# Two edits to a twelve-stage decoder kernel: the loads of the attention strips, and the order of two small jobs in each slot of a feed-forward pipeline

## The chip, the cores and the metric

The kernel runs on one core of a Trainium2 chip. A core has TensorE (PE in the profile, with PEld for its weight loads), VectorE (DVE), ScalarE (ACT), GpSimd (POOL) and SyncE (SP), each with its own in-order instruction stream; they meet through semaphores. The metric is the device time of one execution in microseconds: 2727.01 us before the change, the median of three runs (2725.75 to 2728.04).

## The reference, cut to what matters

The program is a decoder of four layers, each with self attention, cross attention and a feed-forward part, over `x` of 4 sequences by 256 tokens by 128 features and a context of 4 by 512 by 128. After each part comes `x = _layernorm(x + part(x))`. Five of the twelve parts are touched.

Four are softmax attentions with small heads: `l0_attn`, `l1_attn`, `l2_attn` and `l3_xattn`. The last reads:

```python
q = (queries @ Wq.T).reshape(N, -1, H, D)          # N = 4, H = 16, D = 8
energy = jnp.einsum('nqhd,nkhd->nhqk', q, k)
attn = jax.nn.softmax(energy / jnp.sqrt(jnp.float32(E)), axis=3)
out = jnp.einsum('nhql,nlhd->nqhd', attn, v).reshape(N, -1, H * D)
```

The others differ in masks, biases and, for `l1_attn`, 32 half heads of 4 features.

The fifth, `l1_ffn`, is itself a six-layer transformer with 16 heads of 64 features and a local window, followed in each layer by a gated feed-forward step:

```python
q, k = l2norm(q) * qs, l2norm(k) * ksc             # then rotary tables
sim = jnp.einsum('bhwie,bhwje->bhwij', bq, bk2) * QK_SCALE
attn = jax.nn.softmax(jnp.where(mask, -big, sim), -1)
x = attn_out @ Wo + x
a, gate = jnp.split(layernorm(shift(x)) @ W1 + b1, 2, -1)
x = (a * gelu(gate)) @ W2 + b2 + x
```

## The kernel before, in words

The stages run one after the other, each as one block with an instruction list per engine. No scheduler is at work: the order on each engine is the order in which the code writes it.

**Strip attentions** (`Strips`, L194, and the functions after it). The four attentions put the heads of one group into four strips of 32 partitions, so that four small matmuls sit side by side in the array. `h.q` and `h.k` are laid out as `[P, G, B, tokens]`: group, then sequence. Projections come out as `q1` and `k1`, one pair of sequences in one tile row, and `strips_load` (L274) spreads them with DMAs into partitions `at` to `at + hd` of the strips at = 0, 32, 64 and 96. `hd` is 8, in `l1_attn` 4. SP loads pair 0 (sequences 0 and 1). ACT loads pair 1, after it has computed `q1` and `k1` of that pair and filled the pad rows, and before its own attention work (`strips_act`, L435), which starts with the exponentials. A load waits for pads, q and k together and then issues sequence by sequence: four DMAs for q, four for k, and again four and four. Each sequence has a semaphore `heads_in[b]`, and PE waits for it in `scores_free` (L322) before the first scores of that sequence. PE works in slots; in slot t it computes the scores of group t, and from slot 4 (`LAG`) also the transposed scores of group t - 4, which need the row maxima that `strips_shift` (L288) sends from SP by DMA into the strips. Those first slots also hold the projections of pair 1 (`early`).

**The feed-forward stage** (`l1_ffn_layers`, L3158). Twenty-four units (6 layers by 4 sequences) pass through a software pipeline. Four tables, one per engine (L3149 to L3155), give the work of one unit's time in order; `l1_ffn_run` (L3241) plays each table 28 times, with the inner rounds in a loop of 4 units per turn. A unit's time has eight slots, S0 to S7, one per pair of heads. A name such as `T6'` is job T, item 6, of the unit one earlier. Some jobs have a lead, so that `t0` works for the next unit. The jobs that matter here are:

- `S` (L3502): scores. `max` on DVE (L3345), `X` on ACT (L3433, exponentials, four pieces) and `s` on POOL (L3283, scaling) follow.
- `T` (L3516): PE transposes the weights of an item, in the slot two after its scores. `c` (ACT, L3442) copies the result out of PSUM to `pT`. `V` (PE, L3537) multiplies it with the values and waits for that copy.
- `t` (L3485): PE transposes a piece of normalised q or k for a later unit. It waits for POOL's `qk` and for `att` (DVE, L3360) of an earlier item, which frees its PSUM bank. `e` (ACT, L3421) copies its result to `qT` or `kT`.
- `p` (L3464): a projection. `y1`, `mean`, `var`, `spread`, `gate`, `value` and `y2` (L3552 to L3607) are the feed-forward matmuls, one or two per slot, and S6 has none of them.

In the trace T is L3534, t is L3498, c is L3445, e is L3424 and the first piece of V is L3544.

Of the kernel before, what the change touches and what calls it, by code (L numbers as in the profile page):

```python
# [193 lines left out]
class Strips:  # L194
# [636 lines left out]
def l3_xattn(nc, chip):  # L831

    with ExitStack() as ctx:
# [2919 lines left out]
```

## Time and profile before

| what | value |
|---|---|
| median of three runs | 2727.01 us |
| the profiled execution, its own time | 2725.75 us |
| its span, first to last instruction | 2723.9 us |
| mean granted TensorE clock | 0.926 |
| PE busy | 2409.4 us (88%) |
| PEld busy | 1423.7 us (52%) |
| DVE busy | 1616.5 us (59%) |
| ACT busy | 1235.0 us (45%) |
| POOL busy | 1033.6 us (38%) |

The page cuts the span into 40 slices of 68 us. The feed-forward stage runs from 752 to about 1870 us and fills slices 13 to 27: PE's digit is 9 there, DVE's 7 or 8, POOL's 7 or 8, and the granted clock 9, which means 90% or more. The four strip attentions lie at 26 to 170, 489 to 690, 1924 to 2035 and 2289 to 2480 us. Busy time of PE is modelled for the ends of matmuls, so a busy PE is not one at its peak. A row of the timeline has the start in us, the duration in us, the engine, the line, the operation, output and inputs, the shape, the count of merged instructions, and in brackets the idle time before and what ended it.

### The profile page before, as it was taken

The numbers are of one execution on the slowest core, as the hardware profiler recorded it, in microseconds if no ns is written. First come the engines' busy times: TensorE is split into PE (matmuls) and PEld (weight loads), VectorE is DVE, ScalarE is ACT, GpSimd is POOL, SyncE is SP. The second block draws the span as 40 slices with busy tenths as digits, with TensorE's granted clock in tenths as the row PEclk, the third lists the DMA queues.
The fourth block names the chain that finished last, engine by engine and source line by source line (L and its number), as shares of the span: only waits on it lengthen the run. The fifth ranks groups of instructions, "written<-read, shape, count | busy, mean of one in ns | idle before, by whom it ended". The sixth has DMA issues, their size and how long they took to land. (4 is left out here: it accounts for less than half of the span.)

```text
span 2723.9 us, 46399 instructions
## 1 busy us (share of the span) xinstructions
PE 2409.4 (88%) x16011; PEld 1423.7 (52%) x16011; DVE 1616.5 (59%) x3815; ACT 1235.0 (45%) x3220; POOL 1033.6 (38%) x901
## 2 busy tenths in 40 slices
PE   5989998699679999999999999998698996996998
PEld 2446666355435555565656556565356443554443
DVE  3544544475378887888788878885463213573233
ACT  1324452155246666666666666665151111362221
POOL 2010000101188877777777878774100002000000
PEclk7989998798789999999999999999796897797999
DMA  1110000000010000000000000000000000000010
GB/s 59 25 27 1 1 1 1 16 3 2 13 39 5 21 17 14 13 17 25 9 10 25 9 14 21 14 4 1 16 3 16 23 23 12 13 2 24 23 35 19
DMA packets 45344, 41.97 MB, mean 15 GB/s; under 512 B 7421, under 2 KB 35749, under 8 KB 45108
## 3 DMA queue, kind: packets, MB, share of 16 engines
q1 hardware_dynamic: 42612, 36.59, 4.6%
q10 hardware_dynamic: 2496, 2.36, 0.4%
q8 instruction: 133, 2.18, 0.3%
q14 instruction: 103, 0.84, 0.1%
HBM read 33.36 MB, written 0.52 MB: 12 GB/s over the span
## 5 line engine op out<-in xcount | busy, mean ns | idle before, releaser
L3286 POOL TENSOR_TENSOR l1fb_p<-l1fb_p,l1fb_rden 128x640 f32<-128x640 f32 x192 | 240.4, 1252 | 218.6 <-DVE l1fb_rden L3353 218.6
L3278 POOL TENSOR_TENSOR l1fb_rinv<-l1fb_ssq,neghalf 128x8 f32<-128x8 f32 x192 | 319.1, 1662 | 8.5 <-DVE l1fb_ssq L3343 8.4
L3482 PE MATMUL ps<-l1fb_wqkv,l1fb_xs 128*128 128x512 f32 x576 | 298.3, 628 | 9.1 <-DVE l1fb_xs L3309 4.3
L3438 ACT ACTIVATE l1fb_p<-ps,l1fb_shift 128x128 f32<-128x128 f32 (+1 forms) x768 | 282.6, 392 | 0.3
L3280 POOL TENSOR_TENSOR l1fb_qk<-l1fb_qk,l1fb_rinv 128x512 f32<-128x512 f32 x192 | 206.6, 1076 | 15.0
L3445 ACT ACTIVATE l1fb_pT<-ps 128x512 f32<-128x512 f32 x192 | 114.7, 597 | 191.8 <-PE ps L3534 191.8
L3419 ACT ACTIVATE l1fb_sq<-ps 128x512 f32<-128x512 f32 x192 | 114.9, 598 | 169.8 <-PE ps L3482 166.0
L3348 DVE TENSOR_REDUCE l1fb_shift<-ps 128x4 f32<-128x640 f32 x192 | 157.1, 818 | 50.9 <-PE ps L3512 48.9
L3438 ACT ACTIVATION_READ_ACCUMULATOR l1fb_p<-ps,l1fb_shift 128x1 f32 x768 | 168.2, 219 | 0.0
L3534 PE MATMUL ps<-ident,l1fb_p 128*128 128x128 f32 x768 | 125.8, 286 | 41.0 <-ACT l1fb_g L3454 28.6
L3512 PE MATMUL ps<-l1fb_kT,l1fb_qT 64*128 64x128 f32 (+1 forms) x1536 | 147.3, 310 | 0.0
L3336 DVE TENSOR_TENSOR l1fb_r<-ps,l1fb_turn_tab 128x256 f32<-128x256 f32 x384 | 143.1, 414 | 0.0
L3482 PEld LDWEIGHTS ps<-l1fb_wqkv,l1fb_xs 128*128 128x128 f32 x576 | 96.8, 191 | 86.5 <-issue 69.9
L3333 DVE TENSOR_TENSOR l1fb_qk<-ps,l1fb_turn_tab 128x512 f32<-128x512 f32 x192 | 131.8, 687 | 12.1 <-ACT l1fb_sq L3419 9.5
L3338 DVE TENSOR_REDUCE l1fb_ssq<-l1fb_sq 128x8 f32<-128x512 f32 x192 | 129.7, 675 | 0.0
L3512 PEld LDWEIGHTS ps<-l1fb_kT,l1fb_qT 64*128 64x128 f32 x1536 | 100.8, 186 | 50.9 <-issue 50.9
L3498 PE MATMUL ps<-ident,l1fb_qk 128*128 128x128 f32 x768 | 117.1, 275 | 8.7 <-POOL l1fb_qk L3280 6.6
L3276 POOL TENSOR_TENSOR l1fb_qk<-l1fb_qk,l1fb_r 128x512 f32<-128x512 f32 x96 | 121.9, 1269 | 0.0
L3534 PEld LDWEIGHTS ps<-ident,l1fb_p 128*128 128x128 f32 x768 | 80.4, 141 | 77.1 <-ACT l1fb_g L3454 29.9
L2900 DVE TENSOR_TENSOR l3f_mid<-ps,l3f_act 128x512 f32<-128x512 f32 x64 | 44.3, 692 | 125.8 <-PE ps L2968 105.6
L475 DVE TENSOR_REDUCE l3x_nm<-ps 128x1 f32<-128x512 f32 x128 | 82.7, 687 | 58.5 <-PE ps L356 58.3
L447 ACT ACTIVATE l1a_e<-ps 128x512 f32<-128x512 f32 x128 | 69.6, 594 | 95.3 <-PE ps L368 95.2
(708 smaller groups left out, 5425.6 us busy)
## 6 DMA issues: line engine op xcount, KB each, us to landing
l1fb_wqkv<-in_L_ffn_Wqkv SPq DMA_DIRECT2D x24, 256.0 KB, 2.7
l3f_w<-in_L_ffn_W SPq DMA_DIRECT2D x21, 256.0 KB, 3.1
l2f_w<-in_L_ffn_W SPq DMA_DIRECT2D x16, 256.0 KB, 3.1
l1fb_wqkv<-in_L_ffn_Wqkv SPq DMA_DIRECT2D x6, 512.0 KB, 4.1
l1fb_wo<-in_L_ffn_Wo SPq DMA_DIRECT2D x6, 512.0 KB, 4.3
l1fb_w<-in_L_ffn_W SPq DMA_DIRECT2D x6, 341.0 KB, 2.9
l1fb_w<-in_L_ffn_W SPq DMA_DIRECT2D x6, 128.0 KB
x_tok<-in_x SPq DMA_DIRECT2D x1, 512.0 KB
```

Of the source, the lines that this page charges most:

```text
L3276: nc.gpsimd.tensor_tensor(w.qk[:, u, :], w.qk[:, u, :], w.r2[:, 1, :], ALU.add).then_inc(*w.unit_norm.end(f"add{u}"))
L3278: nc.gpsimd.tensor_tensor(w.rinv[:, u, :], w.ssq[:, u, :], chip.neghalf[:, 0:8], ALU.pow).then_inc(*w.unit_norm.end(f"rinv{u}"))
L3280: nc.gpsimd.tensor_tensor(heads(w.qk[:, u, :]), heads(w.qk[:, u, :]), w.rinv[:, u, :].unsqueeze(2).to_broadcast([P, 8, FFN_DH]), ALU.mult) ...
L3286: nc.gpsimd.tensor_tensor(p, p, w.rden[:, c, :, :].rearrange("p j q -> p (j q)").unsqueeze(2).to_broadcast([P, 2 * QT, SEEN]), ALU.mult)\
L3333: nc.vector.tensor_tensor(r1, src, tab(0, slice(0, DH)), ALU.mult)
L3336: last = nc.vector.tensor_tensor(r2[:, :, o], src[:, :, other], tab(1, o), ALU.mult)
L3338: nc.vector.tensor_reduce(w.ssq[:, u, :], heads(w.sq[:, u % 2, :]), AX.X, ALU.add).then_inc(*w.rot.end(f"ssq{u}"))
L3348: nc.vector.tensor_reduce(w.shift[:, c, :, :], ps[:, bank:bank + 2, 0:2 * SEEN].rearrange("p j (q n) -> p j q n", n=SEEN), AX.X, ALU.max, ...
L3438: last = nc.scalar.activation(w.p[:, c % 4, j, q, 0:hi - lo], ps[:, SCORE_BANK(c) + j, lo:hi], ACT.Exp, bias=w.shift[:, c, j, q:q + 1], ac ...
L3482: nc.tensor.matmul(ps[:, PROJ_BANK(u), :], w.xs[:, x.odd, q * P:(q + 1) * P], w.wqkv[:, col:col + 512], start=True, stop=True)\
L3512: last = nc.tensor.matmul(ps[:, bank + j, at:at + n], w.qT[rows, x.odd, c, q * P:(q + 1) * P], w.kT[rows, x.odd, c, key:key + n], start=Fa ...
L3534: last = nc.tensor.transpose(ps[:, ITEM_BANK(c), at:at + P], w.p[:, c % 4, j, q, q * EDGE:q * EDGE + P], chip.ident[:, :])
```

## The change

Two things change, and they don't touch each other.

**Loads.** `strips_load` issues one DMA per strip for both sequences of a pair: 4 for q and 4 for k in place of 16, each with rows of twice the length. The q loads no longer wait for k. `heads_in` counts per pair, so the first scores wait for the loads of both sequences. All loads are on SP: those of pair 1 move from ACT, where they stood ahead of the exponentials, to SP, where they stand ahead of the DMAs of `strips_shift`.

```diff
-        self.heads_in = [count(f"heads_in{b}", 16 * 2 * STRIPS) for b in range(B)]
+        self.heads_in = [count(f"heads_in{i}", 16 * 2 * STRIPS) for i in range(B // PAIR)]
...
-def strips_load(eng, h, i, q1, k1, q_ready, k_ready):
-
-    eng.wait_ge(*h.padded_q.of(i))
-    eng.wait_ge(*q_ready)
-    eng.wait_ge(*h.padded_k.of(i))
-    eng.wait_ge(*k_ready)
-    for n in range(PAIR):
-        b = PAIR * i + n
-        for at in range(0, P, STRIP):
-            eng.dma_start(h.q[at:at + h.hd, :, b, :], q1[at:at + STRIP, i, n * S:(n + 1) * S]).then_inc(*h.heads_in[b].landed())
-        for at in range(0, P, STRIP):
-            eng.dma_start(h.k[at:at + h.hd, :, b, :], k1[at:at + STRIP, i, n * h.NK:(n + 1) * h.NK]).then_inc(*h.heads_in[b].landed())
+def strips_load(sp, h, i, q1, k1, q_ready, k_ready):
+
+
+    pair = slice(PAIR * i, PAIR * i + PAIR)
+    sp.wait_ge(*h.padded_q.of(i))
+    sp.wait_ge(*q_ready)
+    for at in range(0, P, STRIP):
+        sp.dma_start(h.q[at:at + h.hd, :, pair, :].rearrange("d g b n -> d g (b n)"), q1[at:at + STRIP, i, :]).then_inc(*h.heads_in[i].landed())
+    sp.wait_ge(*h.padded_k.of(i))
+    sp.wait_ge(*k_ready)
+    for at in range(0, P, STRIP):
+        sp.dma_start(h.k[at:at + h.hd, :, pair, :].rearrange("d g b n -> d g (b n)"), k1[at:at + STRIP, i, :]).then_inc(*h.heads_in[i].landed())
...
-        if i == 0 and u == 0 and g == 0:
-            eng.wait_ge(*h.heads_in[b].of(0))
+        if i == 0 and u == 0 and g == 0 and b % PAIR == 0:
+            eng.wait_ge(*h.heads_in[b // PAIR].of(0))
...
             strips_load(sp, h, 0, q1, k1, act.done("q0"), dve.done("k0"))
+            strips_load(sp, h, 1, q1, k1, act.done("q1"), act.done("k1"))
...
             strips_pad_keys(nc, chip, h, 1)
-            strips_load(eng, h, 1, q1, k1, act.done("q1"), act.done("k1"))
             strips_act(nc, eng, chip, h, attT)
```

The last two pieces are those of `l0_attn`; the three other attentions have the same two.

**Order in the feed-forward slots.** On PE t now stands ahead of T in every slot, and on ACT e ahead of c. One line of each table:

```diff
-PE_PLAN = """S0 T6' t4' gate01' V6' gate2'    S1 T7' t5' p0 value01' V7' value2' p1    S2 T0 t6' y2' V0 p2    S3 T1 t7' y1 V1 p3
+PE_PLAN = """S0 t4' T6' gate01' V6' gate2'    S1 t5' T7' p0 value01' V7' value2' p1    S2 t6' T0 y2' V0 p2    S3 t7' T1 y1 V1 p3
...
-ACT_PLAN = """c6' e4' X0 gelu0' gelu1' gelu2'    c7' e5' q0 X1 q1    c0 e6' X2 q2    c1 e7' X3 q3
+ACT_PLAN = """e4' c6' X0 gelu0' gelu1' gelu2'    e5' c7' q0 X1 q1    e6' c0 X2 q2    e7' c1 X3 q3
```

On PE, in one of the slots of the feed-forward stage, what stands between the scores (L3512) and the values (L3544) changes as follows (`l1fb_p` are the weights that T turns, `l1fb_qk` is what t turns):

```order
 L3512 MATMUL ps<-l1fb_kT,l1fb_qT 128x160 x2
-L3534 MATMUL ps<-ident,l1fb_p 128x128 x4
-L3498 MATMUL ps<-ident,l1fb_qk 128x128 x4
+L3498 MATMUL ps<-ident,l1fb_qk 128x128 x4
+L3534 MATMUL ps<-ident,l1fb_p 128x128 x4
 L3544 MATMUL ps<-l1fb_pT,l1fb_v 64x128 x2
```

T has moved behind t's four matmuls and now stands directly ahead of V.

On ACT in the same stage, before the change (`l1fb_pT` is written by c, `l1fb_kT` by e, L3438 are the exponentials X, L3419 is the square q):

```order
L3419 ACTIVATE l1fb_sq<-ps 128x512
L3445 ACTIVATE l1fb_pT<-ps 128x512
L3424 ACTIVATE l1fb_kT<-ps 128x512
L3438 ACTIVATE l1fb_p,l1fb_den<-ps,l1fb_shift 128x128
L3438 ACTIVATE l1fb_p,l1fb_den<-ps,l1fb_shift 128x160
```

and after it:

```order
L3419 ACTIVATE l1fb_sq<-ps 128x512
L3424 ACTIVATE l1fb_kT<-ps 128x512
L3445 ACTIVATE l1fb_pT<-ps 128x512
L3438 ACTIVATE l1fb_p,l1fb_den<-ps,l1fb_shift 128x128
L3438 ACTIVATE l1fb_p,l1fb_den<-ps,l1fb_shift 128x160
```

The copy for V has moved from first to second; the exponentials stay behind both.

On SP, at the start of the attention of layer 1, before (`x4` is one DMA for each strip, the shape is that of its destination):

```order
L283 DMA l1a_q<-l1a_q 4x8x256 x4
L285 DMA l1a_k<-l1a_k 4x8x256 x4
L283 DMA l1a_q<-l1a_q 4x8x256 x4
L285 DMA l1a_k<-l1a_k 4x8x256 x4
L295 DMA l1a_q<-l1a_shift 4x2x256 x16
```

and after:

```order
L281 DMA l1a_q<-l1a_q 4x8x512 x4
L285 DMA l1a_k<-l1a_k 4x8x512 x4
L281 DMA l1a_q<-l1a_q 4x8x512 x4
L285 DMA l1a_k<-l1a_k 4x8x512 x4
L295 DMA l1a_q<-l1a_shift 4x2x256 x16
```

Before, the sixteen DMAs are pair 0 alone; after, the first eight are pair 0 and the next eight pair 1, which has left ACT.

## Rows read from the trace of the kernel before

**Rows 1.** Windows, one unit: us, busy of PE, PEld, DVE, ACT, POOL, PEclk, DMA, GB/s.
```profile
1263.90:1310.50 46.60, 44.40 (x308) 28.13 (x307) 38.85 (x98) 31.29 (x97) 37.09 (x30) 1.00 0.10 30
```
**Rows 2.** Waits in 840 to 1840 us: total, times, longest.
```profile
PEld ps L3544 <- ACT l1fb_pT L3445: 25.7, 64, 0.6
...
PEld ps L3534 <- DVE l1fb_g L3400: 16.6, 20, 0.8
```
**Rows 3.** Timeline of slot S6 of a unit: T, t, c, e, V.
```profile
1227.27 0.42 PEld L3534 LDWEIGHTS ps<-ident,l1fb_p 128*128 128x128 f32 x4 [0.17 <-issue]
...
1227.66 0.47 PEld L3498 LDWEIGHTS ps<-ident,l1fb_qk 128*128 128x128 f32 x4
...
1227.96 0.60 ACT L3445 ACTIVATE l1fb_pT<-ps 128x512 f32<-128x512 f32 x1 [0.88 <-PE ps L3534]
...
1228.46 0.59 ACT L3424 ACTIVATE l1fb_kT<-ps 128x512 f32<-128x512 f32 x1
...
1228.67 0.23 PEld L3544 LDWEIGHTS ps<-l1fb_pT,l1fb_v 128*64 128x64 f32 x4 [0.54 <-ACT l1fb_pT L3445]
```
**Rows 4.** Timeline, slot S4: e and V.
```profile
1217.93 0.59 ACT L3424 ACTIVATE l1fb_qT<-ps 128x512 f32<-128x512 f32 x1
...
1218.20 0.20 PEld L3544 LDWEIGHTS ps<-l1fb_pT,l1fb_v 128*64 128x64 f32 x4 [0.33 <-ACT l1fb_pT L3445]
```
**Rows 5.** Timeline, slot S5: e and V.
```profile
1223.24 0.59 ACT L3424 ACTIVATE l1fb_qT<-ps 128x512 f32<-128x512 f32 x1
...
1223.42 0.20 PEld L3544 LDWEIGHTS ps<-l1fb_pT,l1fb_v 128*64 128x64 f32 x4
```
**Rows 6.** Timeline, slot S2: DVE's att7', then t6' on PE.
```profile
1203.90 0.39 DVE L3362 COPY l1fb_attT<-ps 128x256 f32<-128x256 f32 x1
...
1204.34 0.46 PEld L3498 LDWEIGHTS ps<-ident,l1fb_qk 128*128 128x128 f32 x4
```
**Rows 7.** Timeline, slot S1: DVE's att6', then T7' on PE.
```profile
1291.86 0.39 DVE L3362 COPY l1fb_attT<-ps 128x256 f32<-128x256 f32 x1
...
1292.38 0.42 PEld L3534 LDWEIGHTS ps<-ident,l1fb_p 128*128 128x128 f32 x4 [1.49 <-ACT l1fb_g L3454]
```
**Rows 8.** Timeline, slot S3: DVE's att0, then T1 on PE.
```profile
1208.92 0.39 DVE L3362 COPY l1fb_attT<-ps 128x256 f32<-128x256 f32 x1
1209.27 0.42 PEld L3534 LDWEIGHTS ps<-ident,l1fb_p 128*128 128x128 f32 x4 [0.17 <-issue]
```
**Rows 9.** Timeline, attention of layer 1: q ready, SP's first DMAs, PE's start.
```profile
498.26 0.69 DVE L1164 TENSOR_TENSOR l1a_q<-l1a_cosine,l1a_sine 128x512 f32<-128x512 f32 x1
...
501.10 2.69 SPq L283 DMA_DIRECT2D l1a_q<-l1a_q  x4
...
510.55 1.01 PE L414 MATMUL ps<-ident_b 128*128 128x512 bf16 x2 [10.01 <-DMA l1a_k<-l1a_k]
```
**Rows 10.** DMA view, 501 to 516 us, in 40 slices of 0.375 us.
```profile
GB/s 0 0 0 19 68 30 57 41 33 38 46 27 30 25 44 55 36 38 46 46 63 57 55 49 44 52 52 57 55 57 41 49 33 33 19 3 0 0 0 0
DMA packets 576, 0.52 MB, mean 35 GB/s; under 512 B 64, under 2 KB 576, under 8 KB 576
```
**Rows 11.** DMA view, 2295 to 2312 us, in 40 slices of 0.425 us.
```profile
GB/s 0 0 0 67 10 77 0 77 39 58 0 149 10 145 72 72 77 77 46 51 55 84 10 77 58 96 111 39 92 53 77 77 10 5 0 0 0 0 0 0
```
**Rows 12.** Timeline: PE's start in the cross attention of layer 3.
```profile
2305.10 1.01 PE L414 MATMUL ps<-ident_b 128*128 128x512 bf16 x2 [8.39 <-DMA l3x_k<-l3x_k]
```
**Rows 13.** Timeline: PE's start in the attention of layer 0, and ACT's first exponentials.
```profile
51.68 1.01 PE L342 MATMUL ps<-l0a_mq,ident_b 128*128 128x512 bf16 x2 [7.17 <-DMA l0a_k<-l0a_k]
...
79.04 1.09 ACT L447 ACTIVATE l0a_e<-ps 128x512 f32<-128x512 f32 x2 [12.16 <-issue]
```
**Rows 14.** Timeline: the attention of layer 2, where the exponentials begin.
```profile
1967.84 1.28 ACT L447 ACT_TABLE_LOAD   x1 [11.62 <-issue]
...
1969.78 0.79 PE L368 MATMUL ps<-l2a_q,l2a_k 32*128 32x256 f32 x1 [3.15 <-ACT l2a_e L447]
```
**Rows 15.** Windows: the first 5.3 us after that wait.
```profile
1969.70:1975.00 5.30, 5.22 (x38) 2.71 (x38) 2.24 (x4) 2.30 (x6) 0.00 (x0) 0.50 0.01 2
```

More of the change, by code:

```diff
@@ L852, in _ @@
             strips_load(sp, h, 0, q1, k1, act.done("q0"), dve.done("k1"))
+            strips_load(sp, h, 1, q1, k1, act.done("q1"), act.done("k3"))
             strips_shift(sp, h)
@@ L877, in _ @@
             strips_pad_keys(nc, chip, h, 1)
-            strips_load(eng, h, 1, q1, k1, act.done("q1"), act.done("k3"))
             strips_act(nc, eng, chip, h, attT)
@@ L974, in _ @@
             strips_load(sp, h, 0, q1, k1, act.done("q1_0"), dve.done("k1_0"))
+            strips_load(sp, h, 1, q1, k1, act.done("q1_1"), act.done("k1_1"))
             strips_shift(sp, h)
@@ L1000, in _ @@
             strips_pad_keys(nc, chip, h, 1)
-            strips_load(eng, h, 1, q1, k1, act.done("q1_1"), act.done("k1_1"))
             strips_act(nc, eng, chip, h)
@@ L1111, in _ @@
             strips_load(sp, h, 0, q1, k1, dve.done("q0"), dve.done("k0"))
+            strips_load(sp, h, 1, q1, k1, dve.done("q1"), dve.done("k1"))
             strips_shift(sp, h)
@@ L1138, in _ @@
             strips_pad_keys(nc, chip, h, 1)
-            strips_load(eng, h, 1, q1, k1, dve.done("q1"), dve.done("k1"))
             strips_act(nc, eng, chip, h, attT)
@@ L3141 @@
 EDGES = slice(P - EDGE, P)
-PE_PLAN = """S0 T6' t4' gate01' V6' gate2'    S1 T7' t5' p0 value01' V7' value2' p1    S2 T0 t6' y2' V0 p2    S3 T1 t7' y1 V1 p3
-             S4 T2 t0 mean V2 p8 p4           S5 T3 t1 var V3 p9 p5                    S6 T4 t2 V4 p10 p6     S7 T5 t3 spread V5 p11 p7""".split()
+PE_PLAN = """S0 t4' T6' gate01' V6' gate2'    S1 t5' T7' p0 value01' V7' value2' p1    S2 t6' T0 y2' V0 p2    S3 t7' T1 y1 V1 p3
+             S4 t0 T2 mean V2 p8 p4           S5 t1 T3 var V3 p9 p5                    S6 t2 T4 V4 p10 p6     S7 t3 T5 spread V5 p11 p7""".split()
 DVE_PLAN = """inv7' att5' max0 edge6' r7' tab    inv0 att6' max1 edge7' g0' g1' r0 g2'  inv1 att7' max2 edge0 x2' r1  inv2 att0 max3 edge1 r2 x1
               inv3 att1 max4 edge2 centre r3     inv4 att2 max5 edge3 vareps r4          inv5 att3 max6 edge4 diag xs r5  inv6 att4 max7 edge5 xn r6""".split()
-ACT_PLAN = """c6' e4' X0 gelu0' gelu1' gelu2'    c7' e5' q0 X1 q1    c0 e6' X2 q2    c1 e7' X3 q3
-              c2 e0 X4 v8 q4    c3 e1 X5 v9 q5    c4 e2 X6 v10 q6    c5 e3 X7 v11 q7""".split()
+ACT_PLAN = """e4' c6' X0 gelu0' gelu1' gelu2'    e5' c7' q0 X1 q1    e6' c0 X2 q2    e7' c1 X3 q3
+              e0 c2 X4 v8 q4    e1 c3 X5 v9 q5    e2 c4 X6 v10 q6    e3 c5 X7 v11 q7""".split()
 POOL_PLAN = """s7' n6'    s0 n7'    s1 n0    s2 n1    s3 n2    s4 n3 root    s5 n4    s6 n5""".split()
```

## The prediction

> **What bounds the kernel now.** I read the page first, then windows, waits and timelines of the stages that the change touches. The largest stage that it touches is the feed-forward pipeline. One unit there takes 46.6 us [rows 1]. PE is busy for 44.4 of it, at the full granted clock (1.00), while DVE has 38.9, ACT 31.3 and POOL 37.1. So PE sets the pace, and a pause added to PE in a slot is paid in full unless PE would have paused there anyway. The waits of the stage [rows 2] say where it pauses: behind the gelus in S1 (1.49 us, [rows 7]), behind DVE's g2 in S2 (20 times, 16.6 us, 0.83 us each), and a little before V, 64 times, behind the copy c. That last one is what the new order touches.
>
> **The order in S4 to S7.** The timeline of S6 [rows 3] is to be read as two short chains. T's weights are loaded at 1227.27, t's at 1227.66. The copy c starts at 1227.96 and ends at 1228.56; e starts at 1228.46 and ends at 1229.05. V's first weight load comes at 1228.67, 0.11 us after c has ended. t's 0.39 us of PE time lie beside c. Now exchange the two. t and T are both four transposes of the same size, and c and e are both copies of 128x512 that last 0.60 and 0.59 us, so each takes the other's place: e runs where c ran, and c where e ran. c ends at 1229.05, and V can't start before 1229.15 (I take 0.10 us for the handover). V is 0.48 us later, and nothing covers it, since after the scores only T, t and a short feed-forward matmul stand ahead of V.
>
> The same reading in the other slots: in S4, e ends at 1218.52 and V started at 1218.20 [rows 4], so V comes at 1218.62, 0.42 later. In S5, e ends at 1223.83 and V started at 1223.42 [rows 5], 0.51 later. S7 repeats S4 (a single 256-column matmul stands there, `spread` in place of `mean`), 0.42. One unit: 0.42 + 0.51 + 0.48 + 0.42 = 1.83 us. The exponentials X stand behind both copies in either order, so their chain doesn't move, and no other wait of PE in these slots is long enough to swallow the 0.5 us. S4 to S7 hold a t in 23 units (the last unit has no next one): 23 x 1.83 = 42.1 us.
>
> **The order in S0 to S3.** Here long feed-forward matmuls or existing waits lie ahead of V, and c is covered. What counts is whether t can start where it now stands.
> - S1: T7' waits for the gelus until 1292.38 [rows 7], and att6', which t5' needs, ends at 1292.25. So t5' fits into the wait, and what follows T7' comes 0.39 us sooner.
> - S2: T0 waits for g2, which DVE finishes just before att7'. att7' ends at 1204.29 and t6' starts at 1204.34 [rows 6], so t6' can't go earlier than it did. T0 now follows it, and `y2` and V come 0.39 us later. S1 and S2 cancel.
> - S3: t7' needs att0, which ends at 1209.31; T1 had started at 1209.27 [rows 8]. t7' starts at about 1209.36 and pushes the slot by 0.09 us: 23 x 0.09 = 2.1 us.
> - S0: I take it as even. t4' there waits for att5' as t6' does for att7', and the 0.42 us by which S7 is later gives DVE that time.
> - The pipeline's start, before any feed-forward matmul is in the slots, has some three more slots of the kind of S6: 3 x 0.48 = 1.4 us.
>
> Feed-forward stage: 42.1 + 2.1 + 1.4 = **+45.6 us**. Bounds: if the 0.5 us were half absorbed, +23; if S0 lost the 0.39 too and S1 didn't gain, 45.6 + 23 x 0.78 = +64.
>
> **The loads before the first scores.** Before, PE started after 8 of 16 DMAs, with half of the bytes; now it needs all bytes, in 8 DMAs. Which of the two counts is read from the rates.
> - Layer 1: q is ready at 498.95, but SP waited for k and began at 501.10; PE began at 510.55 [rows 9]. Traffic runs from 502.1 to 514.4 [rows 10], 0.52 MB in 12.3 us, at an even 30 to 60 GB/s, longer than SP needs to issue it: here bytes bind. If issue alone bound, PE would start up to 2.15 us sooner, by q's head start. If bytes bind, all is landed at 514.4 - 2.15 = 512.3 and PE starts then or up to 0.9 us later (an estimate), +1.7 to +2.6. I take +2.0, by the nearer row.
> - Layer 3: traffic runs from 2296.3 to 2309.4 [rows 11], bursts reach 149 GB/s and the mean of the busy part is 60. PE began at 2305.10 [rows 12]. q and k are ready together, so no head start. Between 0 (issue) and 2309.4 + 0.9 - 2305.1 = +5.2 (bytes at that mean); I take +3.
> - Layers 0 and 2: half the bytes of layer 3's k. At 60 GB/s, 0.52 MB take 8.7 us; that is from some 1.1 us before the old start, and puts PE's start within -1.1 to +1.4 of 51.68 [rows 13]. I take +0.5 each.
>
> One more weighing of layer 1 against layer 3. The even 30 to 60 GB/s of layer 1 stands beside bursts of 149 in layer 3 [rows 10, 11], and `hd` is 4 partitions per strip there and 8 here. The Trainium skill, in "SBUF — State Buffer", section "Door 1: The DMA port swizzle", has partitions 0 to 3 and 32 to 35 on one port of sixteen, and bandwidth going by the ports reached, so that a 4-partition strip reaches one port and doubled bytes take doubled time. By its 435 GB/s over 16 ports, an estimate, layer 1's start would come 1.6 us later, and layers 0 and 2 about 0.3.
>
> **What leaving ACT gives back.** In layer 2, ACT was busy issuing until 1967.84, then loaded a table for 1.28 us, and PE stood 3.15 us for the exponentials [rows 14]. With the issue on SP, table and all are done while PE still computes scores. The 5.3 us after that wait ran at a granted clock of 0.50, 1.2 GHz [rows 15]; without the wait some of that stays at 2.4 GHz. Between -3.15 and -3.15 - 2.7 (half of the 5.3 us); I take -4.5. In layer 0, the exponentials also began behind the issue, at 79.04 [rows 13], but without a table load and with PE partly held by DVE there: between 0 and half of layer 2's wait, -1.6; I take -0.6. In layers 1 and 3 they waited for PE, not for the issue: 0. SP's later DMAs, `strips_shift` and layer 0's weights, stand behind pair 1's loads now. In layers 0, 2 and 3 those are issued before the first shift is due; in layer 1 they are too, but share its queue. I take 0, with up to +1 us.
>
> Attentions: 2.0 + 3.0 + 0.5 + 0.5 - 4.5 - 0.6 = **+0.9 us**, with ends near -8 and +9.
>
> **Sum.** 45.6 + 0.9 = +46.5 us on the profiled execution, whose own time is 2725.75: 2772.3. The median of the three runs is 1.26 above that execution, so 2773.5.
>
> **Rivals.**
> - *Faster: t fills the waits, and c never held V.* V's 64 pauses of 25.7 us in all are 0.4 us each [rows 2], and in S5 V has none at all [rows 5], so the copy might be incidental. Then the reorder costs nothing in S4 to S7, and t5' and t6' lie in the waits of S1 and S2: 0.39 x 2 x 22 = 17 us gained, about 5 more if loads are bound by issue: 2705. For it: S1, where att6' comes in time. Against: c's end and V's start lie 0.11 us apart in S6 [rows 3], and att7' in S2 [rows 6]. It decides if V's start doesn't move relative to the scores.
> - *No change.* V's delay is covered, because S's next pause or the loop hides it, and the attentions cancel. PE's 44.4 busy of 46.6 speaks against it. 2727 within 5.
> - *Half of it.* DVE or POOL, at 38.9 and 37.1 of 46.6, use the later V to hand over sooner, and S1 and S0 give back about 1 us per unit: +23, 2750.
> - *A lower clock.* The added 0.5 us pauses drop the granted clock for a part of the stage. After 3.15 us of waiting the clock was 0.50 [rows 15]; after the 1.49 and 0.83 us of S1 and S2 the unit's mean stays 1.00 [rows 1]. For a tenth of the stage's 24 x 46.6 = 1118 us at half clock: +112, 2885.
>
> **How the numbers follow.** My forecast, 2773.5, gets 78 in 100, with 2760 to 2788 as its own range. Half of it 9, the lower clock 4, faster 5, no change 4. Within 0.2% (5.5 us, about what a measurement of this kernel can tell) I count the last alone. The range from 2750 to 2788 holds the forecast and most of the half case. Slower: 0.78 + 0.09 + 0.04 = 0.91; same 0.04; faster 0.05.
>
> **What would show it.** In the changed profile: c starts right behind e in S4 to S7, and V's first weight load comes some 0.1 us after c has ended; V's wait for `l1fb_pT` grows from 25.7 us to about 70 or more; the unit takes 48.5 us; T0 in S2 no longer waits for g2, while t6' waits for att7'; PE's first matmul in layer 1 comes about 2 us later after q is ready than its old distance less the head start; the 3.15 us wait in layer 2 is gone. The prediction is wrong if the units stay at 46.6 us, if ACT takes c ahead of e in effect, or if the stage's mean clock leaves 1.00.

## The result and the profile after

| | before | after |
|---|---|---|
| median of the runs | 2726.95 us (2725.75 to 2728.04, 4 runs) | 2771.18 us (2769.55 to 2774.01, 4 runs) |
| ratio of the runs | | 1.0164, 95% interval 1.0149 to 1.0179 |
| span of the profiled execution | 2723.9 us | 2770.1 us |
| mean granted clock | 0.926 | 0.93 |
| PE busy | 2409.4 us | 2399.0 us |

The kernel is 1.6% slower, 44 us, and the forecast of 2773.5 is 2.3 us off. The total came out better than its terms, as the stages show. The stages are read from the profiled executions, which took 2725.75 and 2771.96 us, 46.2 apart. A stage's length is taken here from PE's first instruction in it to PE's first instruction in the next:

| stage | before | after | difference | predicted |
|---|---|---|---|---|
| attention, layer 0 | 156.1 | 158.5 | +2.4 | -0.1 |
| attention, layer 1 | 216.2 | 223.1 | +7.0 | +2.0 |
| cross attention and entry to the feed-forward part, layer 1 | 47.0 | 49.3 | +2.3 | 0 |
| feed-forward pipeline, layer 1 | 1158.3 | 1200.2 | +41.8 | +45.6 |
| attention, layer 2 | 111.7 | 109.3 | -2.5 | -4.0 |
| cross attention, layer 2 | 60.5 | 56.3 | -4.2 | 0 |
| cross attention, layer 3 | 206.2 | 206.9 | +0.7 | +3.0 |

**The pipeline.** A window over one unit in the middle of the stage, of the changed kernel, answers to [rows 1] (us, then busy of PE, PEld, DVE, ACT, POOL, then PEclk, DMA, GB/s):

```profile
1306.77:1354.93 48.16, 44.76 (x307) 28.10 (x306) 37.93 (x98) 31.31 (x98) 37.10 (x30) 1.00 0.07 23
```

The unit is 1.56 us longer, the work on PE is the same (0.4 us more by the model of its ends), and the clock is still 1.00: the rest is waiting. The waits of the changed kernel from 840 to 1840 us, in answer to [rows 2] (total, times, longest):

```profile
PEld ps L3544 <- ACT l1fb_pT L3445: 66.9, 104, 1.0
PEld ps L3498 <- DVE l1fb_attT L3362: 42.0, 70, 1.2
...
PEld ps L3534 <- ACT l1fb_g L3454: 15.9, 20, 1.0
```

V's wait for the copy grew from 25.7 to 66.9 us. t now waits for `att`, and T in S2 no longer for DVE's g2: that row is gone. T's wait for the gelus in S1, 29.9 us before, is 15.9, since t fills part of it. Slot S6 of the changed kernel, in answer to [rows 3]:

```profile
1308.26 0.42 PEld L3498 LDWEIGHTS ps<-ident,l1fb_qk 128*128 128x128 f32 x4 [0.17 <-DVE l1fb_attT L3362]
...
1308.65 0.47 PEld L3534 LDWEIGHTS ps<-ident,l1fb_p 128*128 128x128 f32 x4
...
1308.95 0.60 ACT L3424 ACTIVATE l1fb_kT<-ps 128x512 f32<-128x512 f32 x1 [0.88 <-PE ps L3498]
...
1309.45 0.59 ACT L3445 ACTIVATE l1fb_pT<-ps 128x512 f32<-128x512 f32 x1
...
1310.09 0.20 PEld L3544 LDWEIGHTS ps<-l1fb_pT,l1fb_v 128*64 128x64 f32 x4 [0.98 <-ACT l1fb_pT L3445]
```

The picture is the predicted one: e lies where c lay, c behind it. V starts 0.05 us after c has ended (1310.04); it waited 0.98 us, where it had waited 0.54.

**Layer 1's attention.** SP's issue of the loads, PE's first matmul, then the first shift DMA and the matmul that waits for it, of the changed kernel, in answer to [rows 9]:

```profile
500.57 2.68 SPq L281 DMA_DIRECT2D l1a_q<-l1a_q  x4
503.38 2.63 SPq L285 DMA_DIRECT2D l1a_k<-l1a_k  x4
518.99 1.01 PE L414 MATMUL ps<-ident_b 128*128 128x512 bf16 x2 [16.91 <-DMA l1a_k<-l1a_k]
...
540.14 15.76 SPq L295 DMA_DIRECT2D l1a_q<-l1a_shift  x2
549.59 0.76 PE L368 MATMUL ps<-l1a_q,l1a_k 32*128 32x256 f32 x1 [6.65 <-DMA l1a_q<-l1a_shift]
```

All eight DMAs of pair 0 are issued by 506.0, in 5.4 us where the sixteen took twice as long, yet PE waits 16.91 us and not 10.01. The DMA view of the changed kernel from 499 to 524 us, in slices of 0.625 us, answers to [rows 10]:

```profile
GB/s 0 0 0 0 33 72 30 29 26 26 26 29 46 30 23 29 26 30 39 43 26 26 29 33 52 46 26 26 16 20 0 0 0 0 0 0 0 0 0 0
DMA packets 288, 0.52 MB, mean 21 GB/s; under 512 B 32, under 2 KB 32, under 8 KB 288
```

The same 0.52 MB take 26 slices, 16.3 us, where they took 12.3. Sixteen of the 26 stand at 23 to 30 GB/s. And it happens twice: pair 1's loads are as slow, and the first shift DMA, issued at 540.14, takes 9.45 us until PE goes on. Before, it was issued at 531.77 and PE went on at 536.34, after a wait of 1.76 us.

**The other starts.** PE's first matmul in the attentions of layers 0 and 2 and in layer 3's cross attention, of the changed kernel:

```profile
54.89 1.01 PE L342 MATMUL ps<-l0a_mq,ident_b 128*128 128x512 bf16 x2 [8.72 <-DMA l0a_k<-l0a_k]
...
1996.17 1.01 PE L414 MATMUL ps<-ident_b 128*128 128x512 bf16 x2 [9.19 <-DMA l2a_k<-l2a_k]
...
2356.54 1.01 PE L414 MATMUL ps<-ident_b 128*128 128x512 bf16 x2 [13.96 <-DMA l3x_k<-l3x_k]
```

The waits were 7.17 [rows 13], 7.1 and 8.39 us [rows 12].

### The profile page after: what moved, and what is told of

Same layout as the page of the kernel before. It is cut to its first block and busy times, and to the rows that moved or that the text cites. A ratio compares the mean times of both kernels' runs of the same rounds, so it can differ in the third digit from the quotient of the medians.

```text
span 2770.1 us, 46327 instructions
## 1 busy us (share of the span) xinstructions
PE 2399.0 (87%) x16011; PEld 1416.2 (51%) x16011; DVE 1595.0 (58%) x3815; ACT 1233.6 (45%) x3220; POOL 1037.3 (37%) x901
## 5 line engine op out<-in xcount | busy, mean ns | idle before, releaser
L3438 ACT ACTIVATE l1fb_p<-ps,l1fb_shift 128x128 f32<-128x128 f32 (+1 forms) x768 | 282.7, 393 | 0.3
L3419 ACT ACTIVATE l1fb_sq<-ps 128x512 f32<-128x512 f32 x192 | 114.9, 599 | 173.5 <-PE ps L3482 163.0
L3438 ACT ACTIVATION_READ_ACCUMULATOR l1fb_p<-ps,l1fb_shift 128x1 f32 x768 | 169.0, 220 | 0.0
L3498 PE MATMUL ps<-ident,l1fb_qk 128*128 128x128 f32 x768 | 126.8, 288 | 37.4 <-DVE l1fb_attT L3362 28.8
L3512 PE MATMUL ps<-l1fb_kT,l1fb_qT 64*128 64x128 f32 (+1 forms) x1536 | 147.6, 311 | 0.0
L3534 PE MATMUL ps<-ident,l1fb_p 128*128 128x128 f32 x768 | 117.0, 275 | 13.6 <-ACT l1fb_g L3454 13.2
L3512 PEld LDWEIGHTS ps<-l1fb_kT,l1fb_qT 64*128 64x128 f32 x1536 | 101.0, 187 | 50.9 <-issue 50.9
L3544 PE MATMUL ps<-l1fb_pT,l1fb_v 128*64 128x128 f32 x768 | 84.6, 299 | 45.7 <-ACT l1fb_pT L3445 45.7
L3498 PEld LDWEIGHTS ps<-ident,l1fb_qk 128*128 128x128 f32 x768 | 81.7, 142 | 76.7 <-DVE l1fb_attT L3362 42.2
```

Of the source, the lines that this page charges most:

```text
L3438: last = nc.scalar.activation(w.p[:, c % 4, j, q, 0:hi - lo], ps[:, SCORE_BANK(c) + j, lo:hi], ACT.Exp, bias=w.shift[:, c, j, q:q + 1], ac ...
L3498: last = nc.tensor.transpose(ps[:, TURN_BANK(n), c * S + q * P:c * S + (q + 1) * P], w.qk[:, even + q, at:at + P], chip.ident[:, :])
L3512: last = nc.tensor.matmul(ps[:, bank + j, at:at + n], w.qT[rows, x.odd, c, q * P:(q + 1) * P], w.kT[rows, x.odd, c, key:key + n], start=Fa ...
```

## The experiments

Beside each time stands the ratio to runs of the kernel before on the same chip, with its 95% interval. Where one run was made, there is no interval. "V" in the tables is the time from the end of the scores' weight loads to V's first one, the median over the units' slots.

**The order alone.** The two plan tables of the changed kernel, nothing else.

```diff
-PE_PLAN = """S0 T6' t4' ...
+PE_PLAN = """S0 t4' T6' ...
...
-ACT_PLAN = """c6' e4' X0 ...
+ACT_PLAN = """e4' c6' X0 ...
```

> The new order of the feed-forward slots alone, with the loads as before. My theory: the order costs the same with or without the new loads, 41.8 us, which is what the stage grew by between the two profiles (1158.3 to 1200.1 us); so +42, 2769. V's first weight load 2.00 us after the scores' end in S4 to S7, against 1.54 to 1.63. Rival: part of the stage's growth came from the loads (the granted clock carried over from the attentions); then under +38 here. Second rival: the order also cost time outside its stage, 46; then +46 here and nothing left for the loads.

Measured: 2764.5 us, 1.0127 (1.0109 to 1.0145), +36.3 by the medians. In the profiled execution, which at 2767.2 us was the slowest of its four, the stage grew by 40.8 us and no other changed by more than 0.5. So the order costs 41 us by the profiles and 36 by the medians, and where the difference lies no trace shows. The third clause of the expectation, +46, is out. The second, under +38, is met by the medians' figure, but the reason that it gave is not borne out: the stage alone grew by 40.8 us with the old loads and by 41.8 with the new, so the loads add next to nothing to what the order costs there.

**Which of the two exchanges costs.** First ACT's alone, then PE's alone.

```diff
 PE_PLAN = """S0 T6' t4' ...
-ACT_PLAN = """c6' e4' X0 ...
+ACT_PLAN = """e4' c6' X0 ...
```

> Only ACT's order changed, e ahead of c; PE keeps T ahead of t, the loads are as before. My theory: c is held by whatever stands ahead of it, on PE as on ACT. e must now wait for t, which ends 0.39 us after T; in S6 e starts at 1228.35 in place of 1228.46, c at 1228.86 in place of 1227.96, and V comes 0.85 to 0.9 us later. Four such slots and 23 units: 79 us, some 5 more in S0: +84, 2811. Rival: the order on ACT is free, because PE's own order alone decides: 0. Second rival: one copy of 0.50 us is put ahead of c and nothing more: 4 x 0.5 x 23 = +46, 2773.

```diff
-PE_PLAN = """S0 T6' t4' ...
+PE_PLAN = """S0 t4' T6' ...
 ACT_PLAN = """c6' e4' X0 ...
```

> Only PE's order changed, t ahead of T; ACT keeps c ahead of e, the loads are as before. My theory: c starts as soon as T is done, 0.39 us later than before, so V is 0.38 us later in S4 to S7 and not 0.46: 4 x 0.38 x 23 = 35 us, with 2 in S3 and 1 at the start +38, 2765; of the 42 us of the whole order, four behind ACT's queue. Rival: the copy e ahead of c is what costs, and T's place on PE is covered: under +10. Second rival: e, now 0.4 us later than in the kernel before, holds up the exponentials behind it: over +46.

| | V in S4, S5, S6, S7 | S0 | S1 | one unit | whole |
|---|---|---|---|---|---|
| before | 1.63, 1.54, 1.57, 1.63 | 4.75 | 7.24 | 46.57 | |
| both exchanged | 2.00 in all four | 4.63 | 6.86 | 48.17 | 2764.5 |
| ACT alone | 2.44 in all four | 5.01 | 7.35 | 50.30 | 2814.6, 1.0309 (1.0290 to 1.0328) |
| PE alone | 1.95 in all four | 4.63 | 7.29 | 48.40 | 2776.2, 1.0172 (1.0154 to 1.0190) |

With ACT's order alone, e waits for t, and c behind it. The copies and V in S6 of that run:

```profile
1220.42 0.60 ACT L3424 ACTIVATE l1fb_kT<-ps 128x512 f32<-128x512 f32 x1 [1.31 <-PE ps L3498]
...
1220.91 0.59 ACT L3445 ACTIVATE l1fb_pT<-ps 128x512 f32<-128x512 f32 x1
...
1221.56 0.20 PEld L3544 LDWEIGHTS ps<-l1fb_pT,l1fb_v 128*64 128x64 f32 x4 [1.41 <-ACT l1fb_pT L3445]
```

V's wait is 1.41 us, and the slot 0.84 us longer, close to the 0.85 to 0.9 of the theory. This shows the chain: V waits for c, and c for T and for whatever stands ahead of it on ACT. "The order on ACT is free" is out. With PE's order alone the same rows are:

```profile
1248.50 0.60 ACT L3445 ACTIVATE l1fb_pT<-ps 128x512 f32<-128x512 f32 x1 [1.31 <-PE ps L3534]
1248.99 0.59 ACT L3424 ACTIVATE l1fb_kT<-ps 128x512 f32<-128x512 f32 x1
1249.15 0.20 PEld L3544 LDWEIGHTS ps<-l1fb_pT,l1fb_v 128*64 128x64 f32 x4 [0.92 <-ACT l1fb_pT L3445]
```

c starts as soon as T is done, and V is 0.05 us sooner than with both exchanged. So 0.32 to 0.41 us of each slot's 0.37 to 0.46 come from T's place on PE. But the whole is 12 us slower than with both exchanged, where I had expected it 4 faster; the second rival (exponentials held up behind the late copy) took it. The weights that T7' loads in S1, first with PE alone, then (from the run with the order alone) with both:

```profile
1316.46 0.42 PEld L3534 LDWEIGHTS ps<-ident,l1fb_p 128*128 128x128 f32 x4 [0.74 <-ACT l1fb_g L3454]
```

```profile
1314.35 0.42 PEld L3534 LDWEIGHTS ps<-ident,l1fb_p 128*128 128x128 f32 x4 [0.31 <-ACT l1fb_g L3454]
```

In S0, c6' waits for T6'; then come e4', the four exponentials, a table load and the gelus that T7' needs. With c ahead of e, all of that starts when T6' is done; with e ahead of c, the first copy is made during that wait. So ACT's exchange, which costs 0.05 us in four slots, returns 0.43 us in S1, 0.23 per unit on balance, 5.3 in 23 units. In the profiles the stage is 8.4 us longer with PE's order alone; most of the other 3 lie in the units at the turn of the loop, up to 51.84 us against 50.47, which I didn't take apart. The last 3 of the medians' 12 us are not in this stage of the two profiles, and their place stays open.

**The new order where it gains.** Only S1; the diff is cut to the jobs of that slot.

```diff
-PE_PLAN  ... S1 T7' t5' p0 ...
+PE_PLAN  ... S1 t5' T7' p0 ...
...
-ACT_PLAN ... c7' e5' q0 X1 q1 ...
+ACT_PLAN ... e5' c7' q0 X1 q1 ...
```

> The new order in slot S1 alone (t5' ahead of T7' on PE, e5' ahead of c7' on ACT), all other slots and the loads as before. My theory: t5' fits in the wait for the gelus, S1 gets 0.38 us shorter as in the changed kernel, and g2, which T0 of S2 waits for, comes 0.38 us sooner too, because the chain value01, g0, g1, r0, g2 starts behind T7' and t5': -0.38 x 22 = -8.5 us, 2718.5. Rival: T0's wait for g2 grows by what S1 gives (in the changed kernel S1 and S2 cancel): 0. Second rival: t5' isn't ready in the wait of most units and pushes T7': +5.

Measured: 2722.3 us, 0.9980 (0.9969 to 0.9992), stage -5.2. Of the four units of a turn of the loop, two take 46.13 to 46.15 us, 0.43 less, so S1's gain passes through S2: the rival that T0 would take it is out. The size, 8.5 us, was not reached, for the other two don't have it: the one at the loop's turn takes 48.9 us (48.7 before), and the next 46.50. In that one DVE is late with att6', by the tables of the layer (first row), and t5' waits:

```profile
1288.85 1.02 DVE L3319 TENSOR_TENSOR l1fb_turn_tab<-l1f_xpos,l1f_spread 128x128 f32<-128x128 f32 x6
...
1290.44 0.42 PEld L3498 LDWEIGHTS ps<-ident,l1fb_qk 128*128 128x128 f32 x4 [1.41 <-DVE l1fb_attT L3362]
```

**Then the tables moved into a pause.** On top of the new order in S1, DVE's `tab` goes from S0 to S1.

```diff
-inv7' att5' max0 edge6' r7' tab    inv0 att6' max1 edge7' g0'
+inv7' att5' max0 edge6' r7'    inv0 att6' max1 edge7' tab g0'
```

> As the run with the new order in S1 alone, and DVE's tables of a new layer (L3319, 1.05 us, once in four units) moved from S0 to S1 behind edge7', where DVE waits 3.06 us for value01. In the unit with these tables att6' was late and t5' waited until 1.41 us after the scores (e4_s1_only). My theory: that unit now also gives 0.38 us, so 6 x 0.38 = -2.3 us against e4_s1_only, and all in all -8 against the kernel before in the stage. Rival: t5' isn't held by the tables: no change against e4_s1_only (-5.2 in the stage).

Measured: 2720.1 us, 0.9972 (0.9960 to 0.9983); against the run with S1's order alone, no difference that can be told (the stage is -2.3, with 2.6 us more in its first unit alone). S1 of that unit fell from 7.16 to 6.80 us as expected. But S6 rose from 5.28 to 5.63: t2 starts there 0.30 us later, and the profile names DVE's `att`. What was gained in one slot was given back five slots later, a step that I hadn't followed, and why DVE is late there I didn't look further into.

**T the other way.** In S4 to S7, T ahead of the scores. Two of the four slots:

```diff
-S4 T2 t0 mean V2 p8 p4      S5 T3 t1 var V3 p9 p5
+T2 S4 t0 mean V2 p8 p4      T3 S5 t1 var V3 p9 p5
```

> T goes the other way: in S4 to S7 it stands ahead of the scores of its slot (T2 S4 t0, T3 S5 t1, T4 S6 t2, T5 S7 t3); everything else as before. My theory: V is held by the chain T, c, and the earlier T runs, the more of c is covered; T is ready there (its weights were scaled by POOL one slot before), so V's wait for the copy goes: the slots fall from 5.31, 5.22, 5.28 and 5.31 us to about 5.0, 1.0 to 1.1 us per unit, x 23 = -24 us, 2704. Rival: T ahead of the scores puts off the scores, their maxima and exponentials by 0.39 us, and PE waits for those instead: 0 to +10. Second rival: c isn't what V waits for, and the place of T is indifferent: 0.

Measured: 2763.4 us, 1.0135 (1.0115 to 1.0154): 36 us slower where I expected 24 faster, and more than the rival allowed; a unit takes 48.11 us. Around S6 of that run: ACT's copy of a projection, T, then DVE's edge and the first V matmul.

```profile
1242.01 0.60 ACT L3430 ACTIVATE l1fb_v<-ps 128x512 f32<-128x512 f32 x1 [0.75 <-PE ps L3482]
...
1242.65 0.42 PEld L3534 LDWEIGHTS ps<-ident,l1fb_p 128*128 128x128 f32 x4 [0.66 <-ACT l1fb_v L3430]
...
1245.18 0.24 DVE L3358 STREAM_TRANSPOSE l1fb_pE<-l1fb_p 32x64 f32<-32x64 f32 x1
...
1245.57 0.44 PE L3544 MATMUL ps<-l1fb_pT,l1fb_v 128*64 128x128 f32 x4 [0.70 <-DVE l1fb_pE L3358]
```

Two things that I had not read. T4 also waits for `v9`, the copy that frees its PSUM bank, and that copy comes from the projection just ahead; the wait is 0.66 us, and 60 such waits take 39.4 us between 840 and 1840 us. And V waits for `edge` too, which on DVE stands behind the maxima of these same scores: scores, max, edge end 1.4 us after the scores' weight loads. V starts there at 1.50 us, against 1.54 to 1.63 in the kernel before. So c was nearly level with another chain, and the earlier T brought V forward by 0.04 to 0.13 us only.

**The loads alone.** All of the new loads, the old order.

> The new loads alone, with the order of the feed-forward slots as before. My theory, from the difference between the changed kernel and the one with only the order changed (2771.2 - 2764.5): +6.7, 2734, of which the attention of layer 1 has 7, that of layer 0 has 2.4, and that of layer 2 gives back 2.5. Rival, the prediction's own terms: +0.9, 2728. Second rival: the two edits work on each other through the granted clock, so the loads alone come out below 0.

Measured: 2733.8 us, 1.0019 (1.0008 to 1.0030). Attention of layer 1 +6.9, of layer 2 -1.3, layer 2's cross attention -4.0, layer 0 +2.2, the feed-forward pipeline +2.5. By the medians the two edits cost +36.3 and +5.6, together 41.9, against a measured 44.2 for both, which is within the scatter of the medians. The prediction's +0.9 for the loads was too low.

**Split: only moved, only merged.** First 16 DMAs per pair with rows of 1 KB, all on SP; then 8 merged ones per pair, with pair 1 on ACT. The first diff is against the kernel before, the second against the run with all of the new loads; `l0_attn` stands for the four.

```diff
             strips_load(sp, h, 0, q1, k1, act.done("q0"), dve.done("k0"))
+            strips_load(sp, h, 1, q1, k1, act.done("q1"), act.done("k1"))
...
-            strips_load(eng, h, 1, q1, k1, act.done("q1"), act.done("k1"))
```

> All loads on SP, but still 16 DMAs per pair with rows of 1 KB and a semaphore per sequence; feed-forward order as before. Theory A, the merged DMAs are slow and the queue is second: PE's first matmul of layer 1's attention keeps its 20.6 us behind the stage's first instruction (changed kernel 27.5), but the first shift DMA stands behind 16 issues of 0.67 us that begin near 525.9, so it lands near 541 in place of 536.3; that stage +1 to +3, layer 2's -2.5, the whole 2725 to 2728. Theory B, the queue alone is what makes it slow: the stage +7 as in the changed kernel.

```diff
-            strips_load(sp, h, 1, q1, k1, act.done("q1"), act.done("k1"))
...
             strips_pad_keys(nc, chip, h, 1)
+            strips_load(eng, h, 1, q1, k1, act.done("q1"), act.done("k1"))
```

> 4 and 4 merged DMAs with rows of 2 KB, but pair 1 stays on ACT; feed-forward order as before. Theory A: PE's first matmul in layer 1's attention comes 27 us after the stage's first instruction as in the changed kernel, the wait for the first shift goes back from 6.65 to 2 to 3 us since its queue is free, and the stage is +4 to +6; layer 2's attention keeps its 3 us wait for the exponentials, about 0. Theory B, the queue alone: the stage +0 to +1.

Only moved: 2741.4 us, 1.0049 (1.0032 to 1.0066), so worse than the whole set of new loads. Layer 0's attention +6.1, layer 1's +3.1, layer 2's +4.6, the feed-forward pipeline +4.0. Theory A's +1 to +3 in layer 1 was met within 0.1, and theory B's +7 is out; but the whole, 2725 to 2728, was missed, since I didn't foresee that layers 0 and 2 and the pipeline would be longer too. Layer 1 in this run:

```profile
537.12 2.63 SPq L285 DMA_DIRECT2D l1a_k<-l1a_k  x4
539.81 18.81 SPq L295 DMA_DIRECT2D l1a_q<-l1a_shift  x3
543.26 0.76 PE L368 MATMUL ps<-l1a_q,l1a_k 32*128 32x256 f32 x1 [5.43 <-DMA l1a_q<-l1a_shift]
```

The shift DMA goes out right behind the sixteenth load. That is a queue's wait. The wait for the shift is 4.2 us in layer 0 and 5.5 in layer 2 here, where the kernel before had none that shows.

Only merged: 2734.1 us (one run; before 2728.2). Layer 1 is +6.8, the same as with everything on SP, and so neither theory has it right:

```profile
533.97 2.63 ACTq L285 DMA_DIRECT2D l1a_k<-l1a_k  x4
...
539.89 22.50 SPq L295 DMA_DIRECT2D l1a_q<-l1a_shift  x3
548.89 0.76 PE L368 MATMUL ps<-l1a_q,l1a_k 32*128 32x256 f32 x1 [6.20 <-DMA l1a_q<-l1a_shift]
```

SP's queue holds nothing else here and the shift still takes 9.0 us (9.45 in the changed kernel). My expectation of 2 to 3 us for its wait was wrong: with merged loads the queue doesn't matter. Pair 1's DMAs were issued by 536.6; at the 16.3 us that pair 0's took, they drain at about 547, and the shift comes through then, whichever queue it is on. Where the two meet below the queues isn't shown by this run. In layer 2, PE's 3.15 us wait for the exponentials is gone although the loads stayed on ACT: half the issues is enough for that. The cross attention behind it is 4.1 us shorter, as with all of the new loads. The attention itself gives 1.4, which says little: in six kernels that left its loads as they were it came out between 1.3 us shorter and 1.8 longer.

**The order of the strips.** The new loads with neighbouring DMAs aimed at distant partitions, in the loop for q (shown) and in that for k.

```diff
-    for at in range(0, P, STRIP):
+    for at in (0, 64, 32, 96):
```

> The new loads with the strips taken in the order 0, 64, 32, 96; feed-forward order as before. Theory P: two neighbouring strips share one way into the memory (0 with 32, 64 with 96), so two DMAs in a row can't run side by side; alternated they can, traffic of 0.52 MB falls from 16 us to 10 to 12 and PE's first matmul in layer 1 comes 21 to 23 us after the stage's first instruction in place of 27.5. Theory R: a row of 2 KB is slow by itself, wherever it goes: 27 us, no change.

Layer 1 in this run, and then its DMA view from 498 to 518 us in slices of 0.5 us:

```profile
511.82 1.01 PE L414 MATMUL ps<-ident_b 128*128 128x512 bf16 x2 [12.22 <-DMA l1a_k<-l1a_k]
...
538.06 0.76 PE L368 MATMUL ps<-l1a_q,l1a_k 32*128 32x256 f32 x1 [1.86 <-DMA l1a_q<-l1a_shift]
```

```profile
GB/s 0 0 25 53 70 29 25 53 33 29 37 61 49 41 57 53 53 49 53 49 61 49 45 33 33 8 0 0 0 0 0 0 0 0 0 0 0 0 0 0
```

The same bytes in the same rows take 12 us and not 16.3, PE's first matmul comes 22.4 us after the stage's first instruction (changed kernel 27.5), and the wait for the shift falls from 6.6 to 1.86. "Rows of 2 KB are slow by themselves" is out: with them, which strips follow each other decides. Whether it was the length of the rows or the size of the DMAs, 64 KB for 32, that brought the order of the strips to bear isn't told apart, since merging doubled both. The whole took 2724.4 us (one run; before 2728.2, with runs from 2723.6 to 2732.7, so no gain is shown). The Trainium skill, in "SBUF — State Buffer", section "Door 1: The DMA port swizzle", has partitions 0 to 3 and 32 to 35 on one port and 64 to 67 with 96 to 99 on another, at 435 GB/s over 16 ports, which is 27 GB/s for one. The trace agrees: 23 to 30 GB/s in 16 of 26 slices with the strips in the order 0, 32, 64, 96, and 45 to 61, up to about two ports' worth, in 13 of 24 with them alternated. That what strips 0 and 32 share is this port fits the two levels; no run here tells it from something else that the two might share.

**The same for the kernel before.** Its loads unchanged but for that order.

> The loads of the kernel before (16 DMAs, rows of 1 KB, pair 1 on ACT), with the strips in the order 0, 64, 32, 96; all else as before. Theory P (neighbouring strips share one way in): also here DMAs in a row get out of each other's way; layer 1's traffic is then bound by issue (0.67 us each) and PE's wait ahead of its first matmul falls from 10.0 to 8 or 8.5 us, the others by 0.5 us. Rival: 43 GB/s at rows of 1 KB is already what issue allows, 10.0 us stays.

Measured: 2711.8 us (one run; before 2726.9, with runs from 2724.4 to 2733.2). Layer 1 in this run:

```profile
508.54 1.01 PE L414 MATMUL ps<-ident_b 128*128 128x512 bf16 x2 [8.46 <-DMA l1a_k<-l1a_k]
...
533.32 0.45 PE L368 MATMUL ps<-l1a_q,l1a_k 32*128 32x256 f32 x1 [0.22 <-DMA l1a_q<-l1a_shift]
```

The waits fall as theory P said, from 10.0 to 8.46 us, and from 1.76 to 0.22 for the shift; layer 3's start from 8.39 to 7.5. The stages gained more than these: -7.9 in layer 1 and -5.8 in layer 3. The rest goes with the granted clock. In layer 3, from PE's start and 10 us on (us, then busy of PE, PEld, DVE, ACT, POOL, then PEclk, DMA, GB/s):

```profile
2296.50:2306.50 10.00, 9.49 (x34) 4.08 (x35) 3.37 (x6) 0.60 (x1) 0.00 (x0) 0.72 0.12 32
2306.50:2321.50 15.00, 13.39 (x80) 7.33 (x78) 7.46 (x12) 4.79 (x4) 0.00 (x0) 1.00 0.05 19
```

In the kernel before the same two windows had 0.50 and 0.83. In layer 1 the 20 us from 536 on ran at 0.96 where the kernel before had 0.87 from 540 on. But part of layer 1's gain may be scatter: in the run with T ahead of the scores, whose code there is as before, this stage was 3.2 us shorter too.

**What helped, together.** Strips alternated in all four attentions; q's loads no longer waiting for k; the loads merged and all on SP in layer 2 alone; S1's order; the tables moved.

> What the runs favoured, in one kernel: strips in the order 0, 64, 32, 96 with rows of 1 KB in the attentions of layers 0, 1 and 3 (q's loads not waiting for k), merged rows of 2 KB on SP in the same order in layer 2 alone, t5' ahead of T7' and e5' ahead of c7' in S1, and the tables in DVE's pause in S1. My theory: the parts act in different stages and add up: -14 (e9_alternate_1k), -3 to -7 (e10_s1_tab), -5 in the attention and cross attention of layer 2 (e7_strip_order there: -4.7 and -2.3), together -22 to -26, 2703. Rival: the gains in layers 1 and 3 of e9_alternate_1k were the scatter between runs that unchanged stages also show (2 to 3 us per attention): then -10 or less, 2717.

Measured: 2700.1 us, 0.9884 (0.9862 to 0.9906), 1.2% faster than the kernel before. Attention of layer 1 -10.2, of layer 2 -3.6, cross attentions -6.1 in layer 2 and -3.4 in layer 3, the pipeline -2.8. This is the whole of the set; what each part gives in it was not measured one by one.

## Why the prediction held in the sum, and where it did not in its steps

- *V is held by c, S4 to S7.* Mechanism right, size slightly off: V starts 0.37, 0.46, 0.43 and 0.37 us later for a predicted 0.42, 0.51, 0.48 and 0.42. I had taken 0.10 us from c's end to V; it is 0.05. That makes 1.63 per unit and not 1.83.
- *S1 and S2 cancel, S3 +0.09.* S1 -0.38, S2 +0.39, S3 +0.10: right.
- *S0 even.* It was -0.12: att5' is in time, and the gate starts 0.12 us sooner behind the scores. Together a unit is 1.60 us longer and not 1.9.
- *The pipeline's start.* Taken as 1.4 us; the first two units are 6.2 us longer with the order alone (60.45 to 64.33 and 42.60 to 44.93), of which 3.2 are two ordinary units. Before the steady state T and t wait for DVE and POOL in slots that the prediction didn't open. The term missed by 1.6. In sum 41.8 for 45.6.
- *Layer 1's loads: the step that failed.* Predicted +2.0, measured +6.8 at PE's start (16.91 us of waiting for 10.01), outside the +1.7 to +2.6 that I gave. I assumed that bytes bind at the rate seen before, 12.3 us for 0.52 MB. But this rate belonged to the old rows and their sequence. With rows of twice the length in the same order of strips they take 16.3 us, and 12 with the strips alternated. The prediction also weighed a rule of the Trainium skill ("SBUF — State Buffer", section "Door 1: The DMA port swizzle"), but the estimate of 1.6 us that it gave beside it, without its working, was too low as well. With DMAs for strips 0 and 32 in a row, the rate stood at 23 to 30 GB/s in 16 of 26 slices, about one port's 27 GB/s.
- *strips_shift, "0, with up to +1".* Failed: 4.9 us more of waiting in layer 1, partly regained later in the stage (+6.8 and +4.9 became +7.0). With merged loads it is their slow traffic and not the shared queue, by the only-merged run (6.20 us of waiting with the queue free) and by the alternated one (1.86 with it shared); with sixteen small DMAs the queue does it.
- *Layer 3, +3.* The start was 5.6 us later, beyond my upper bound of 5.2, but the stage grew by 0.7 only. Windows from PE's start and 10 us on, of the kernel before:

```profile
2305.10:2315.00 9.90, 9.66 (x28) 4.09 (x30) 2.58 (x4) 0.60 (x1) 0.00 (x0) 0.50 0.15 27
2315.00:2330.00 15.00, 14.08 (x70) 7.30 (x66) 6.44 (x10) 4.79 (x4) 0.00 (x0) 0.83 0.01 3
```

and of the changed one:

```profile
2356.54:2366.40 9.86, 9.40 (x34) 4.10 (x35) 3.17 (x5) 0.60 (x1) 0.00 (x0) 0.70 0.12 25
2366.40:2381.40 15.00, 13.60 (x81) 7.33 (x78) 7.46 (x13) 4.79 (x4) 0.00 (x0) 1.00 0.17 24
```

The clock went back to 2.4 GHz sooner (0.50 and 0.83 became 0.70 and 1.00), and the work caught up by 4.9 us. It isn't the longer wait that did it, or not alone: with the strips alternated in rows of 1 KB, the wait was shorter than before (7.5 us for 8.39), the two windows had 0.72 and 1.00, and the stage again gave 4.9 us more than its start. Why the clock rose sooner in both stays open.

- *Layer 2, -4.5 and +0.5.* The 3.15 us wait is gone as said: the table load is at 2011.61 and the first exponentials at 2021.46, waiting for PE. The stage gave 2.5, of which 1.3 could be scatter (see the only-merged run). Why the exponentials come sooner I had only half right: fewer issues do it as well as leaving ACT. That its cross attention would give 4.2 was not foreseen. The untouched code there ran at a higher clock; its middle 20 us before and after:

```profile
2060.00:2080.00 20.00, 15.89 (x78) 13.20 (x79) 10.31 (x33) 4.22 (x12) 1.94 (x4) 0.76 0.00 0
```

```profile
2110.20:2130.20 20.00, 15.68 (x91) 13.08 (x91) 12.19 (x40) 5.01 (x14) 1.94 (x4) 0.92 0.00 1
```

- *Layer 0.* +2.4 for -0.1, but here no verdict is possible. In seven profiles in which this stage's code was as before it took 155.9 to 158.4 us. The same holds for 1.1 of the 2.3 us in layer 1's cross attention and the entry behind it, which also show in the run with T ahead of the scores; the other 1.2 lie in the entry, and what causes them stays open.

So the sum was near by luck, because two errors cancelled: between the profiled executions, 46.2 us apart for a predicted 46.5, the pipeline was 3.8 us too high and everything else 3.5 us too low (+4.4 for +0.9). The rivals "faster", "half of it" and "lower clock" are out for the pipeline: V's start moved relative to the scores, the unit is 48.17, the clock 1.00.

## What to carry to other kernels

Where the engine that sets the pace waits for a short copy, two places count: that of the copy's producer in its queue, and that of the copy in its own. Read them together, with what stands behind them, over all slots and not only the one in view. Before merging transfers, look at which partitions consecutive ones go to: here the merged loads in the old order of strips cost 5.6 us, and alternating the strips of the unmerged ones gave 15 in the one run made of it. And a start that is delayed is not a stage that is delayed; compare stages in several profiles before a gain of 2 us is believed.

## What the runs showed of the hardware that I had not expected

- The order of the destination strips counts: 0.52 MB in rows of 2 KB took 16.3 us with the strips in the order 0, 32, 64, 96 and 12 in the order 0, 64, 32, 96, with nothing else changed in the loads.
- Such traffic also delays a small DMA on another, empty queue: the 8 KB shift took 9.0 us beside merged loads on ACT's queue, 4.6 beside rows of 1 KB there, and 3.0 with these alternated.
- The granted clock carries a change into untouched code, either way: -4.2 us in layer 2's cross attention, +1.6 us in the second unit of the pipeline in three of the runs with other loads (0.96 in place of 1.00 there). In layer 3's cross attention it gave 4.9 us both behind a longer wait and behind a shorter one.
